# Landing counters and waits of the attention gathers in a four-layer graph network

### What does this kernel compute?

```python
h = (x @ W_att).reshape(n, H, D)
a_src = jnp.einsum('nhc,hc->nh', h, att_src)
a_dst = jnp.einsum('nhc,hc->nh', h, att_dst)
e = a_src[src] + a_dst[dst]
e = jnp.where(e > 0, e, SLOPE * e)
m = jax.ops.segment_max(e, dst, num_segments=n)
e = jnp.exp(e - m[dst])
s = jax.ops.segment_sum(e, dst, num_segments=n)
alpha = e / (s[dst] + SM_EPS)
msg = alpha[:, :, None] * h[src]
out = jax.ops.segment_sum(msg, dst, num_segments=n)
att_out = out.mean(axis=1) + bias_att
```

### What does the change do?

The four counters are dealt to the four pairs of a group: gathers 0 and 1 of every group count on counter 0, gathers 2 and 3 on counter 1, and so on. GpSimd no longer waits once per group for the group four back; from the seventh pair on it waits in front of each pair until the pair two back has landed. The wait for a free place in the ring is as before. `there` asks all four counters for 32 per group.

```diff
@@ -1760,7 +1760,7 @@
                         gather_tile(e, k, gathered[:, TRING - 1, k, :], k)
                     for g in range(EARLY):
                         for r in range(QUAD):
-                            gather_tile(e, g * QUAD + r, gathered[:, g, r, :], g)
+                            gather_tile(e, g * QUAD + r, gathered[:, g, r, :], r // 2)
...
@@ -2157,11 +2157,12 @@
                                 gates = loaded(gate[0:1, g:g + GATES], mybir.EngineType.Pool, 1, NQ)
                             e.wait_ge(s_sum, (gates[g % GATES] & 511) + SUMS0)
                             e.sem_inc(s_pace, 1)
-                        if g >= TSEMS:
-                            e.wait_ge(s_tile[g % TSEMS], 16 * QUAD * (g // TSEMS) + 16)
-                            e.sem_inc(s_pace, 1)
                         for r in range(QUAD):
-                            gather_tile(e, min(g * QUAD + r, T - 1), gathered[:, g % TRING, r, :], g % TSEMS)
+                            if r % 2 == 0 and 4 * g + r // 2 > 4 * EARLY + 1:
+                                back = 4 * g + r // 2 - 2
+                                e.wait_ge(s_tile[back % TSEMS], 32 * (back // TSEMS) + 48)
+                                e.sem_inc(s_pace, 1)
+                            gather_tile(e, min(g * QUAD + r, T - 1), gathered[:, g % TRING, r, :], r // 2)
...
@@ -2409,7 +2410,7 @@
                     def there(groups):
                         n = groups & 255
                         for k in range(TSEMS):
-                            e.wait_ge(s_tile[k], (((n + (TSEMS - 1 - k)) >> 2) << 7) + 16)
+                            e.wait_ge(s_tile[k], (n << 5) + 16)
                             e.sem_inc(s_pace_sp, 1)
                         e.sem_inc(s_there, 1)
```

### What did one profiled run look like?

The page is one execution under the profiler, slowest core; times in us unless marked ns, Lnnn a source line. Parts: engine busy times, 40 slices in busy tenths (PEclk is TensorE's granted clock), DMA queues, the critical chain, the costliest instruction groups (busy, mean ns, idle before and its releaser), DMA issues. The chain is left out here.

```text
span 8142.4 us, 147096 instructions
## 1 busy us (share of the span) xinstructions
PE 6357.3 (78%) x38830; PEld 4446.1 (55%) x38831; DVE 6227.0 (76%) x16834; ACT 4850.6 (60%) x11241; POOL 5343.7 (66%) x4893
## 2 busy tenths in 40 slices
PE   6988888888679999577777777777777777777774
PEld 3555545555468888466666666667433333333332
DVE  7999999999789999499999999998544444444443
ACT  5777777777468888355555555552454555455552
POOL 4888888888746565677777777752455555555555
PEclk9999999999889999566666666665688888888886
DMA  5444444444411111233333333333121221221221
GB/s 131 71 71 71 71 77 72 73 73 71 75 39 24 24 24 24 60 64 65 64 64 65 64 65 65 64 55 95 39 60 48 54 54 48 54 54 48 54 54 43
DMA packets 626461, 487.11 MB, mean 60 GB/s; under 512 B 513289, under 2 KB 530030, under 8 KB 616344
## 3 DMA queue, kind: packets, MB, share of 16 engines
q0 software_dynamic: 281600, 185.95, 18.9%
q1 hardware_dynamic: 342455, 293.43, 12.4%
q10 hardware_dynamic: 2304, 6.55, 0.3%
HBM read 303.43 MB, written 182.13 MB: 60 GB/s over the span
## 5 line engine op out<-in xcount | busy, mean ns | idle before, releaser
L977 POOL DMA_INDIRECT acc<-val,idx x1116 | 1722.7, 1544 | 380.5 <-issue 318.2
L3033 POOL DMA_INDIRECT rows_l<-relation_table,idx x1302 | 1244.6, 956 | 1004.9 <-DMA rows_l<-relation_table,idx 680.0
L1601 POOL DMA_INDIRECT tile_rows<-att_row_table,src_by_tile x1620 | 1531.2, 945 | 503.0 <-issue 490.1
L3238 PE MATMUL banks<-h_parts,dense_onehot 128*128 128x448 bf16 x6510 | 1411.8, 377 | 561.8 <-ACT dense_onehot L2985 561.8
L748 PE MATMUL banks<-part 128*128 128x490 bf16 (+1 forms) x7440 | 1570.0, 366 | 219.4 <-DVE part L831 219.3
L3238 PEld LDWEIGHTS banks<-h_parts,dense_onehot 128*128 128x128 bf16 x6510 | 648.1, 103 | 1257.4 <-issue 750.1
L2270 PE MATMUL banks<-tile_rows,prob 128*128 x4032 | 855.9, 380 | 539.0 <-DVE kept_l L2368 537.8
L748 PEld LDWEIGHTS banks<-part 128*128 128x128 bf16 x7440 | 694.3, 97 | 997.8 <-DVE part L831 281.5
L2270 PEld LDWEIGHTS banks<-tile_rows,prob 128*128 128x128 f32 x4032 | 770.8, 285 | 637.1 <-issue 637.1
L3150 DVE TENSOR_TENSOR h_nodes<-banks,dense_mask_j 128x448 f32<-128x448 f32 x310 | 193.7, 625 | 1041.4 <-PE banks L3238 1027.6
L907 ACT ACTIVATE digit_distance<-iota_row,dst_digits_negated 128x128 bf16<-128x128 f32 (+1 forms) x3224 | 868.8, 357 | 2.2 <-ACT dst_digits_negated L896 0.2
(11 more groups left out here) (449 smaller groups left out, 12063.0 us busy)
## 6 DMA issues: line engine op xcount, KB each, us to landing
src_rows<-src_by_column SPq DMA_DIRECT2D x63, 1152.0 KB, 5.9
piece_sums<-kept_l SPq DMA_DIRECT2D x252, 264.0 KB
running_sums<-run SPq DMA_DIRECT2D x62, 832.0 KB, 3.9
attr<-in_edge_attr SPq DMA_DIRECT2D x61, 624.0 KB
tile_rows<-att_row_table,src_by_tile POOLq DMA_INDIRECT x1620
rows_l<-relation_table,idx POOLq DMA_INDIRECT x1302, 2.4
dense_code_rows<-src_by_column SPq DMA_DIRECT2D x62, 320.0 KB
acc<-val,idx POOLq DMA_INDIRECT x1116, 3.2
```

Of the source, the lines that this page charges most:

```text
L977: e.indirect_dma_start(acc_d[k], bass.IndirectOffsetOnAxis(ap=idx[h][:, r:r + 1], axis=0), val[h][:, r, :], None, compute_op=ALU.add).then ...
L1601: e.indirect_dma_start(to, None, hx_d, bass.IndirectOffsetOnAxis(ap=src_col[:, t:t + 1], axis=0))\
L3033: e.indirect_dma_start(g[h][:, r, :], None, y3_d, bass.IndirectOffsetOnAxis(ap=idx[h][:, r:r + 1], axis=0))\
L3238: last = e.matmul(ps[4 + b][:, 0:WJ], hot[h][:, k, m * P:(m + 1) * P], parts3[:, n, k * WJ:(k + 1) * WJ], start=(k == 0 and n == 0), stop= ...
```

### What were the times without the change?

| what | value |
|---|---|
| median time | 8147.45 us |
| the profiled execution | 8144.27 us, span 8142.4 us |
| VectorE (DVE) busy | 6227.0 us, 76% of the span |
| GpSimd (POOL) busy | 5343.7 us, 66% |
| TensorE (PE) busy | 6357.3 us, 78% |
| attention gathers, L1601 | 1620 of them, first at 3394.1, last at 5427.0 us |
| their busy time, their idle time | 1531.2 us, 503.0 us, of which 490.1 "issue" |
| relation gathers, L3033 | 1302; 1244.6 us busy, 1004.9 us idle, of which 680.0 waiting for a DMA |

### Faster or slower?

The kernel now needs 4.0% more time.

The kernel became slower: 8477.64 us (median) against 8146.74 us, a ratio of 1.0405 with a 95% interval of 1.0394 to 1.0417. The profiled execution spans 8466.3 us instead of 8142.4, that is 323.9 us more. All of it lies in the attention loop. From its first to its last start the row of gathers took 5427.0 - 3394.1 = 2032.9 us before and takes 5810.6 - 3392.5 = 2418.1 us now, 385.2 us more; the last running sum starts at 5860.0 us instead of 5531.1, 328.9 us later.

What follows compares the result with a forecast made beforehand. VectorE was taken to bound the attention loop, 2064 us against 2025 us of gathers. The added waits, already met, summed to 0 us, giving 8149 us, range 8130 to 8240.

Steps and rivals of the forecast that it cites:

- What sets the pace: Attention loop: VectorE sets the pace, 2064 us against 2025 us of gathers; GpSimd could lose only about 39 us.
- Waits that are already met cost nothing: Attention gathers: a met wait should cost nothing; a group's eighth gather and the next start 1.25 us apart like all others.
- The landing time: Attention gathers: restart 3.20 us after start, as in the relation loop, against 3.75 us, leaving 0.55 us.
- added waits: Attention loop: waits before every pair instead of every eight gathers are already met; sum 0 us.
- a few delayed landings per hundred: Attention loop: a few late gather landings per hundred would stay hidden in GpSimd's 39 us.
- The strongest way to the other side: Attention loop: piece stores delay restart to 4.6 us, 810 pairs lose 344 us, 39 hidden, about 8450 us; slower chance 0.14.

### Why was the prediction wrong?

**The main cause.** The new waits leave a gather 3.75 us (three steps of 1.25 us) to land, and the 264 KB store of piece sums that SyncE sends once per turn holds one gather up beyond that. In front of 194 of the 810 pairs GpSimd waited more than 1 us for a landing, and it restarted 5.6 us (median) after the start of the gather that it waited for. With the distance set to three pairs, all else as changed, the kernel took 8155.68 us (1.0003 of the time before), and with the distance as changed and the store cut to an eighth the gathers' span fell from 2418.1 to 2065.4 us, near the 2032.9 us of before. Both halves are needed: the store and the short window.

**What sets the pace: right.** The forecast was that VectorE set the pace (8.19 us a turn), and that GpSimd was so near that it could lose only about 39 us in the stage. The gathers lost 385.2 us from first to last start; the end of the loop moved by 328.9 us. The rest came out of the lead of the gathers: from the last gather to the last running sum there were 104.1 us before and 49.4 us after, 54.7 us. So there was a cushion of about 55 us where 39 were named: the same order, and small against the loss.

**Waits that are already met cost nothing: right.** With the same number of waits and the same counters, but four pairs back, the idle time in front of the gathers was 503.0 us, as before the change.

**The landing time: this is the step that failed.** The forecast took 3.20 us from start to restart, read in the relation loop, a later stage, and said that "if attention's rows land as soon, 0.55 us is left". Attention's held rows do not land as soon: 5.6 us in place of 3.20. Those relation rows came from a stretch in which the landings were not held up. In attention, 252 stores of 264 KB go out among the 1620 gathers, one for every six or seven. The term "added waits" was sized 0 us and measured 386.2 us of idle time, 386.2 / 252 = 1.5 us per store. The range went up to 8240 us for "a few delayed landings per hundred"; it was about one pair in four (194 of 810). The trace of before held the answer. GpSimd restarts 0.78 us after the last step of the counter, so a gather has to land within 3.0 us of its start; of 195 gathers of before that are the last of their group, for which the counter's steps tell the landing, 28% took longer than that, and the slowest 5.0 us.

**The strongest way to the other side: right in its mechanism.** The forecast's case for a slower kernel named the stores on the shared DMA engines, a restart after 4.6 us (a figure for which it gave no row), and 8450 us. It had every pair delayed by a little; in fact one pair in about four is delayed by much (5.6 us). The two errors nearly cancel (344 us of loss on that branch, 386.2 measured), so it is luck that 8450 lies so near the 8477.64 us measured. This case got a chance of only 0.14.

**How the stall may keep itself up.** SyncE waits for landings and issues stores in one program, in order. Before, its stores waited for VectorE's last running sum; the DMA queue waits of SyncE from 3500 to 5400 us there (total, times, longest):

```profile
SPq L2419 <- DVE kept_l L2368: 1184.7, 202, 6.9
SPq L2413 <- DMA tile_rows<-att_row_table,src_by_tile: 271.0, 50, 9.1
```

After the change, from 3500 to 5800 us, only landings are left (the code is one line further down):

```profile
SPq L2414 <- DMA tile_rows<-att_row_table,src_by_tile: 1959.7, 768, 5.9
```

So now the landing of a group releases the turn's store (the copy of the logits at 4512.15 and the store at 4512.32 us follow the same signal), the store falls on a gather of the next group that is then in flight, and that gather's late landing stalls GpSimd again. In 190 of the 194 waits over 1 us the gather waited for counts on the first counter, that of the first pair of a group, as this order would have it. That the store follows the landing is read from the traces; that this adds to the loss is not shown: whether the loss would be smaller if stores and landings drifted against each other was not tried.

### What carries over to other kernels?

A window of outstanding transfers has to cover the latest landing, not the usual one: take the time from start to restart under the load of the stage in which it will run, and ask which other transfer shares the DMA engines there and when that one lands. Where two engines run within 2% of each other, a throttle on the one that does not set the pace has almost no room; one pair more in flight took this one from 1.0405 times the time before (8477.64 us) to 1.0003 (8155.68 us). A median landing says little: the page gives 2.5 us for these gathers, but that stands on the 405 gathers of one counter, that of the last pair of a group, and the held ones nearly all count on another.

### What did the runs show of the hardware?

In the stall shown, the store is not shared packet by packet with a gather that comes a moment later. From 4513.2 to 4514.3 us the records show 846 packets of the store and none of the gathers. In the Trainium skill, "DMA: Bandwidth & Descriptors", section "Queues, rings and completion order", an engine takes turns between its queues but drains a whole packet, of at most 64 descriptors, before it switches. The trace fits packets at that limit: the store's 264 KB in rows of 264 B are 1024 rows, 64 for each of 16 engines if they are dealt evenly, and 846 of them go by without a gather between. The same sentence gives 9 to 17 descriptors as typical; how they are packed here no run shows.

A gather that is begun just ahead of a store lands with the store. In the changed kernel 127 gathers, each the last of its pair, were begun 0.3 to 0.6 us before a store was issued, and their counters were full 4.8 us after their start (median), about when the store, which lands 4.4 us after its issue (median), had landed. With the store cut to an eighth it was 3.0 us (77 gathers), and with three pairs back those begun 0.6 to 1.2 us before a store took 2.5 us (53 gathers), like gathers far from any store.

The name behind an idle time is no cost in itself. With four pairs back 241 idle times in front of gathers (73.5 us) are ended by a DMA, each about the 0.30 us that stands in front of every gather, and the sum of 503.0 us is that of the kernel before. Only the idle time above 0.30 us was lost.

The busy time of a gather on GpSimd, 0.94 us, is not its transfer: the landing comes 2.5 us after the issue in the median of those that the page has. The Trainium skill, "Perfetto Trace Analysis", section "DMA Instruction — SWDGE (GPSIMD)", says that the recorded end is that of making the descriptors, and the trace agrees: 0.94 us busy, 2.5 us to landing.
